# Expert lists without gate fields, gates gathered from a table in DRAM, four lists made ahead and the first expert's rows in halves

**Profile.** How to read it: one execution, slowest core, us unless ns; L and a number is a source line. 1 busy time by engine, 2 the same in 40 slices (tenths; PEclk the granted TensorE clock), 3 DMA queues, 4 the chain that set the end, 5 groups by cost and what they waited for, 6 DMA issues and landing times.

```text
span 302.5 us, 5589 instructions
## 1 busy us (share of the span) xinstructions
PE 249.6 (83%) x1852; PEld 230.2 (76%) x1852; DVE 219.0 (72%) x671; ACT 181.9 (60%) x460; POOL 155.9 (52%) x164
## 2 busy tenths in 40 slices
PE   3999995879999999999611123999999999999980
PEld 3789884758898898899501022999999999999970
DVE  0597998499999888897577776246977879777430
ACT  1558657425564664666567602377879888889630
POOL 5421411588788877864379912325354543433422
PEclk9999999999999999999955555799999999999997
DMA  7999000001711111122286631113568586713113
GB/s 207 338 349 369 10 2 0 0 0 22 295 53 54 38 56 48 37 70 72 86 297 187 231 139 37 35 38 35 189 161 299 101 274 185 187 38 36 17 20 35
DMA packets 17104, 35.12 MB, mean 116 GB/s; under 512 B 2866, under 2 KB 12466, under 8 KB 14900
## 3 DMA queue, kind: packets, MB, share of 16 engines
q1 hardware_dynamic: 14004, 30.57, 29.6%
q0 software_dynamic: 3072, 4.20, 8.5%
HBM read 28.46 MB, written 6.29 MB: 115 GB/s over the span
## 4 chain that ended last, share of the span: by engine, by line
PE 64%; DVE 19%; issue 5%; ACT 3%; DMA 3%; SPq 2%; POOL 2%; DVEq 0%; POOLq 0%; ACTq 0%
PE bank L570 9%; PE bank L684 5%; PE bank L685 5%; PE bank L686 5%; PE attended L553 5%; PE bank L667 4%; PE bank L669 4%; PE bank L668 4%; DVE hits L943 3%; PE bank L561 2%; PE bank L621 2%; PE bank L544 2%; PE bank L535 2%; PE bank L537 2%; PE bank L536 2%
## 5 line engine op out<-in xcount | busy, mean ns | idle before, releaser
L1381 POOL DMA_INDIRECT out_dram<-ys,idx x16 | 27.8, 1737 | 38.0 <-ACT ys L1269 35.9
L1060 DVE TENSOR_TENSOR hm_lo<-hm,hm_hi 128x512 fp32r<-128x512 f32 x32 | 22.0, 691 | 25.2 <-ACT hm_hi L1260 23.5
L1369 POOL DMA_INDIRECT xe<-xn_rows,idx x16 | 18.7, 1169 | 38.0 <-PE attended L649 15.6
L684 PE MATMUL bank<-w_lo,hm_hi 128*128 128x256 f32 x128 | 37.5, 293 | 0.5 <-DVE hm_lo L1060 0.5
L685 PE MATMUL bank<-w_hi,hm_hi 128*128 128x256 f32 x128 | 36.2, 283 | 0.0
L686 PE MATMUL bank<-w_hi,hm_lo 128*128 128x256 f32 x128 | 36.2, 283 | 0.0
L1178 ACT ACTIVATE qT<-bank 128x512 f32<-128x512 f32 x16 | 9.6, 597 | 34.6 <-PE bank L544 34.6
L570 PE MATMUL bank<-wo,oT 128*128 128x256 f32 x128 | 30.3, 380 | 0.0
L667 PE MATMUL bank<-xeT_lo,w_hi 128*128 128x256 f32 x96 | 27.5, 286 | 0.0
L668 PE MATMUL bank<-xeT_hi,w_hi 128*128 128x256 f32 x96 | 27.4, 285 | 0.0
L669 PE MATMUL bank<-xeT_hi,w_lo 128*128 128x256 f32 x96 | 27.3, 285 | 0.0
(11 more groups left out here) (207 smaller groups left out, 819.7 us busy)
## 6 DMA issues: line engine op xcount, KB each, us to landing
w<-in_w1T_dram SPq DMA_DIRECT2D x4, 1024.0 KB, 5.0
w<-in_w2T_dram SPq DMA_DIRECT2D x4, 1024.0 KB, 7.0
w_odd<-in_w1T_dram SPq DMA_DIRECT2D x4, 1024.0 KB, 5.0
w_odd<-in_w2T_dram SPq DMA_DIRECT2D x4, 1024.0 KB, 6.1
w<-in_xT_dram SPq DMA_DIRECT2D x4, 512.0 KB, 8.2
xs<-in_x_dram SPq DMA_DIRECT2D x4, 512.0 KB, 9.0
out_dram<-x SPq DMA_DIRECT2D x16, 128.0 KB, 1.7
xn_rows<-xn SPq DMA_DIRECT2D x16, 128.0 KB, 1.7
```

What stands on the lines that cost most here:

```text
L684: pe.matmul(Y[s][:, 0:H], hm_hi[:, f, col], w2_lo[:, p, f, :], start=(f == 0), stop=False)
L1060: dve.tensor_tensor(hm_lo[:, 2 * g:2 * g + 2, :], hm[:, 2 * g:2 * g + 2, :], hm_hi[:, 2 * g:2 * g + 2, :].bitcast(F32), ALU.subtract).then ...
L1381: pool.indirect_dma_start(out_rows, bass.IndirectOffsetOnAxis(ap=idx[:, e, s:s + 1].bitcast(U32), axis=0), ys[:, p, s, :], None, compute_o ...
```

**Timings so far.**

| | before |
|---|---|
| median of 3 runs | 306.33 us (305.68 to 306.77) |
| the profiled execution's own time | 304.63 us |
| its span | 302.5 us |
| mean granted clock | 0.927 |
| busy: PE, DVE, ACT, POOL | 249.6, 219.0, 181.9, 155.9 us |
| PE in the chain that ended last | 64% |

**Computes.**

```python
probs = jax.nn.softmax(xn @ router_w.T + router_b, axis=-1)
gates, idx = jax.lax.top_k(probs.T, cap)           # cap = 2048 // 8 = 256 tokens per expert
xe = xn[idx]
hmid = gelu(jnp.einsum('ech,efh->ecf', xe, fc1_w) + fc1_b[:, None, :])
ye = jnp.einsum('ecf,ehf->ech', hmid, fc2_w) + fc2_b[:, None, :]
weighted = (ye * gates[..., None]).reshape(-1, h)
out = jnp.zeros((T, h)).at[idx.reshape(-1)].add(weighted)
gate_sums = jnp.zeros((T, 1)).at[idx.reshape(-1)].add(gates.reshape(-1, 1))
out = out / jnp.maximum(gate_sums, 1e-09)
```

**Modification.** The lists carry token numbers alone (4 columns). The gates go as rows of 8 experts into a table in DRAM (2048 x 8), and for each expert two indirect DMAs fetch the gate rows of its tokens, of which ScalarE takes one column. Slots are signed: negative for the first half, positive for the second, unselected ones far away; `column` is the absolute value. The one-hots of expert 0 are made in two halves. The lists of experts 0 to 3 are made before expert 0's first product, with three PSUM places in turn, those of 4 to 7 behind the first products of experts 0 to 3. The rows of expert 0 are transposed and split by halves. Between these steps TensorE runs matmuls whose output nobody reads (`keep_busy`: 10 in all, 128x512 in bfloat16). The gate arithmetic stands after three of the lists.

```diff
+        gate_rows = sb("gates", [P, NT, E])
         slotcol = sb("slotcol", [P, P, NT], BF16)
-        late_half = sb("late_half", [P, P])
         column = sb("column", [P, P], BF16)
-        gate3 = sb("gate3", [P, ET, 3], BF16)
-        entry = sb("entry", [P, ET, 4 + 6], BF16)
-        fields = sb("fields", [P, 2, NT, 4 + 6], BF16)
-        ge = sb("ge", [P, E, CS])
+        entry = sb("entry", [P, ET, 4], BF16)
+        ge = sb("ge", [P, E, CS, E])
...
+        AHEAD = 4
...
+        SEL_SLOT = 5
+        SEL_COLUMN = 6
+        XE_FIRST = bank[1], bank[6]
+        def list_bank(e):
+            return bank[7] if e in (1, 3) else bank[0]
...
-            for e in range(1, E):
+            for e in range(1, 4):
+                w_load(e)
+            sp.wait_ge(s_gates, 1)
+            sp.dma_start(gate_dram.rearrange("(t q) e -> q t e", q=P), gate_rows[:]).then_inc(s_gate_rows, 16)
+            for e in range(4, E):
...
+            def lists(e, p):
+                if e == 0:
+                    pe.wait_ge(s_oh_half, 1)
+                    pe.wait_ge(s_entry, 2)
+                else:
+                    pe.wait_ge(s_oh, e + 1)
+                    pe.wait_ge(s_entry, 4)
+                at_least(pe, s_idx, e if e >= AHEAD else e - 1)
                 for t in range(NT):
-                    mm = pe.matmul(LIST[:, cols], onehot[:, p, :, t], fields[:, p, t, cols],
+                    if e == 0 and t == NT // 2:
+                        pe.wait_ge(s_oh, 1)
+                    mm = pe.matmul(list_bank(e)[:, 0:4], onehot[:, p, :, t], entry[:, e * NT + t, :],
                                    start=(t == 0), stop=(t == NT - 1))
                 mm.then_inc(s_il, 1)
-            def lists(e, p, r):
-                pe.wait_ge(s_oh, 2 * e + 2)
-                if e == 0:
-                    pe.wait_ge(s_taken, 1)
-                    listing(0, 0, slice(4, 10))
-                    return
-                pe.wait_ge(s_ge, e)
-                listing(e, p, slice(0, 10))
...
+            def first_turn(s):
+                pe.wait_ge(s_xe_first[s], 16)
+                for k in range(KH):
+                    mm = pe.transpose(XE_FIRST[s][:, k * P:(k + 1) * P], xe[:, 0, s, k * P:(k + 1) * P], ident)
+                mm.then_inc(s_xeT_first if s == 0 else s_xeT, 1)
+            def keep_busy(n):
+                for _ in range(n):
+                    pe.matmul(bank[4][:, :], identb, constb[:]
...
-            first_lists()
-            xe_turn(0, 0, 0)
-            lists(0, 0, 0)
-            lists(1, 1, 0)
+            lists(0, 0)
+            keep_busy(3)
+            for e in range(1, AHEAD):
+                lists(e, e % 2)
+            keep_busy(2)
+            first_turn(0)
+            keep_busy(2)
+            first_turn(1)
+            keep_busy(3)
             for e in range(E - 1):
                 p, r = e % 2, e // 2
                 first(e, p, r)
-                if e + 2 < E:
-                    lists(e + 2, p, r + 1)
+                if e + AHEAD < E:
+                    lists(e + AHEAD, p)
...
-            dve.scalar_tensor_tensor(out=slot[:], in0=slotg[:], scalar=FAR, in1=slote[:],
+            dve.scalar_tensor_tensor(out=slot[:], in0=slotg[:], scalar=FAR - P + 0.5, in1=slote[:],
                                      op0=ALU.add, op1=ALU.add).then_inc(s_sel, 1)
-            dve.wait_ge(s_sel, 5)
-            dve.tensor_scalar(late_half[:], slot[:], P - 0.5, None, ALU.is_gt).then_inc(s_sel, 1)
-            dve.wait_ge(s_sel, 6)
-            dve.scalar_tensor_tensor(out=column[:], in0=late_half[:], scalar=-float(P), in1=slot[:],
-                                     op0=ALU.mult, op1=ALU.add).then_inc(s_sel, 1)
-            late_of = late_half[:].unsqueeze(2)
-            dve.tensor_tensor(entry[:, 0:NT, 2:4], tokid[:, 0:NT, :], late_of[:, 0:NT, :].to_broadcast([P, NT, 2]),
-                              ALU.mult).then_inc(s_entry, 1)
-            def one_hots(e, p, r):
+            dve.wait_ge(s_sel, SEL_SLOT)
+            dve.scalar_tensor_tensor(out=column[:], in0=slot[:], scalar=-1.0, in1=slot[:], op0=ALU.mult, op1=ALU.max)\
+               .then_inc(s_sel, 1)
+            def entries(some):
+                n = some.stop - some.start
+                of = slot[:, some].unsqueeze(2).to_broadcast([P, n, 2])
+                dve.scalar_tensor_tensor(out=entry[:, some, 0:2], in0=of, scalar=0.0, in1=tokid[:, some, :],
+                                         op0=ALU.is_lt, op1=ALU.mult).then_inc(s_entry, 1)
+                dve.scalar_tensor_tensor(out=entry[:, some, 2:4], in0=of, scalar=0.0, in1=tokid[:, some, :],
+                                         op0=ALU.is_gt, op1=ALU.mult).then_inc(s_entry, 1)
+            def one_hots(e, p):
                 at_least(dve, s_il, e - 1)
                 dve.tensor_tensor(onehot[:, p], column[:, e * NT:(e + 1) * NT].unsqueeze(1).to_broadcast([P, P, NT]),
                                   slotcol[:], ALU.is_equal).then_inc(s_oh, 1)
...
-            flat = gate[:].rearrange("q e t -> q (e t)")
-            dve.scalar_tensor_tensor(out=flat, in0=slot[:], scalar=CAP - 0.5,
+            def take_list(e):
+                dve.wait_ge(s_il, e + 1)
+                with nc.allow_low_precision("sums of two integers below 2048"):
+                    dve.tensor_reduce(idx[:, e, :], list_bank(e)[:, 0:4].rearrange("q (s f) -> q s f", f=2), AX.X,
+                                      ALU.add).then_inc(s_idx, 1)
+            entries(slice(0, NT))
+            dve.wait_ge(s_sel, SEL_COLUMN)
+            for h in range(2):
+                some = slice(h * NT // 2, (h + 1) * NT // 2)
+                dve.tensor_tensor(onehot[:, 0, :, some], column[:, some].unsqueeze(1).to_broadcast([P, P, NT // 2]),
+                                  slotcol[:, :, some], ALU.is_equal).then_inc(s_oh_half if h == 0 else s_oh, 1)
+            entries(slice(NT, ET))
+            take_list(0)
+            one_hots(1, 1)
+            one_hots(2, 0)
+            take_list(1)
+            one_hots(3, 1)
+            take_list(2)
+            dve.scalar_tensor_tensor(out=gate[:].rearrange("q e t -> q (e t)"), in0=slot[:], scalar=float(P),
                                      in1=prob[:].rearrange("q e t -> q (e t)"),
                                      op0=ALU.is_lt, op1=ALU.mult).then_inc(s_sel, 1)
-            dve.wait_ge(s_sel, 8)
+            dve.wait_ge(s_sel, SEL_COLUMN + 1)
             dve.tensor_reduce(gsum[:], gate[:].rearrange(by_tile), AX.X, ALU.add).then_inc(s_sel, 1)
...
+            take_list(3)
+            dve.wait_ge(s_sel, SEL_COLUMN + 2)
             dve.tensor_scalar(gsum[:], gsum[:], 1e-9 * SHRINK, None, ALU.max).then_inc(s_sel, 1)
+            dve.wait_ge(s_sel, SEL_COLUMN + 3)
             dve.reciprocal(grec[:], gsum[:]).then_inc(s_sel, 1)
-            dve.wait_ge(s_sel, 11)
-            dve.tensor_tensor(gate[:], gate[:], grec[:].unsqueeze(1).to_broadcast([P, E, NT]), ALU.mult)\
-               .then_inc(s_sel, 1)
-            dve.wait_ge(s_sel, 12)
-            dve.tensor_copy(gate3[:, :, 0], flat).then_inc(s_sel, 1)
-            dve.wait_ge(s_sel, 13)
-            dve.tensor_tensor(gres[:], flat, gate3[:, :, 0], ALU.subtract).then_inc(s_sel, 1)
-            dve.wait_ge(s_sel, 14)
-            dve.tensor_copy(gate3[:, :, 1], gres[:]).then_inc(s_sel, 1)
-            dve.wait_ge(s_sel, 15)
-            dve.tensor_tensor(gate3[:, :, 2], gres[:], gate3[:, :, 1], ALU.subtract).then_inc(s_sel, 1)
-            dve.wait_ge(s_sel, 16)
...
-            dve.wait_ge(s_entry, 6)
...
+            def first_low():
+                for s in range(CS):
+                    if s == 0:
+                        dve.wait_ge(s_xeh_first, 1)
+                    else:
+                        dve.wait_ge(s_xeh, 1)
+                    half = slice(s * P, (s + 1) * P)
+                    for k in range(KH):
+                        ins = dve.scalar_tensor_tensor(out=xeT_lo[:, k, half], in0=XE_FIRST[s][:, k * P:(k + 1) * P],
+                                                       scalar=nw[:, k:k + 1], in1=xeT_hi[:, k, half].bitcast(F32),
+                                                       op0=ALU.mult, op1=ALU.subtract)
+                        if s == 1:
+                            ins.then_inc(s_xes, 1)
...
-            take_fields(0, 0, 0)
-            one_hots(1, 1, 0)
-            take_fields(1, 1, 0)
-            xe_low(0, 0, 0)
-            take_lists(0, 0, 0)
-            take_lists(1, 1, 0)
+            first_low()
             for e in range(E):
                 p, r = e % 2, e // 2
-                ahead = e + 2 < E
+                ahead = e + AHEAD < E
                 if e:
                     add_bias(0, e - 1, 1 - p, (e - 1) // 2)
                     add_bias(1, e - 1, 1 - p, (e - 1) // 2)
                 if ahead:
-                    one_hots(e + 2, p, r + 1)
-                    take_fields(e + 2, p, r + 1)
+                    one_hots(e + AHEAD, p)
```

(124 more changed lines are left out.)

**Forecast.** TensorE, never resting from expert 0's first product on, was taken as the bound. Terms of 2.4, 1.7 and 2.3 us made 6.4 us, less 0.2 us for gathers: 306.3 - 6.2 = 300.1 us, range 298.3 to 303.0 us.

**After the run.** The kernel now needs 1.3% less time.

| | before | changed |
|---|---|---|
| median | 306.25 us (305.68 to 306.77, 4 runs) | 302.43 us (302.08 to 302.59, 4 runs) |
| ratio, 95% interval | | 0.9874 (0.9854 to 0.9894) |
| profiled execution, its span | 304.63 us, 302.5 us | 302.59 us, 300.8 us |
| GpSimd busy | 155.9 us | 173.4 us |

The median falls by 3.8 us; 6.2 us were forecast.

What follows compares the result with a forecast made beforehand.

Steps and rivals of the forecast that it cites:

- the three terms of the gain: Earlier start of expert 0's first product 2.4 us, earlier high clock 1.7 us, two fewer lists among the products 2.3 us.
- A start 2.4 us earlier: Before expert 0's first product: gather some 0.7 us earlier, halved rows about 0.7 us, list and wait gone; taken as 2.4 us.
- some tenths: At expert 0's gather: one-hots made beside it may slow its issue by some tenths of a us, counted against the start.
- The high clock by the first product, 1.7 us: On TensorE, nearly dense from 178.8 us on: high clock by the first product instead of 3.5 us at half speed; 1.7 us.
- Two lists out of the product stage, 2.3 us: On TensorE among the products: four lists of 1.15 us instead of six, saving 2.3 us.
- I take off 0.2 us for GpSimd's 16 more gathers, which fit in its idle time: On GpSimd, busy 5.90 of 14 us: 16 more gathers fit its idle time; 0.2 us deducted from the 6.4 us gain.
- The strongest way to slower, late gate rows that hold the weighing: ScalarE's weighing waits for late gate rows, holding bias and next second product; 1 us for each of 7 experts, giving 307 us.

**Why the gain was 3.8 us and not 6.2 us.**

The forecast was 300.1 us with a range of 298.3 to 303.0 us; the kernel took 302.43 us. The direction and the three terms of the gain were right in kind; the gain was forecast too large by 2.4 us, 1.1 us of it by a cost at the end of the program that the forecast left out, and 0.75 us by the start. The main cause of the gain is that TensorE, which hardly rests from the first expert product to the last, begins them 1.65 us earlier, has the full clock from their start, and has two lists fewer among them; together 5.35 us to the last matmul. Of that 1.3 us is lost at the very end, where GpSimd closes the program with a DRAIN of 3.98 instead of 2.67 us. The times in the steps below are distances in single traces, mostly from the slots, that is, from the start of the VectorE step that makes `slot`.

1. *A start 2.4 us earlier.* The first product of expert 0 started 11.76 instead of 13.41 us after the slots: 1.65 us. The first gather was issued 0.8 us earlier (0.7 us forecast). Yet the last row of expert 0 landed 9.24 us after the slots, against 9.20 us before: nothing was gained up to there. What was mis-sized is the cost of work in the gather's shadow, put down as "some tenths". One-hots beside the gather stretched the issue of its second half from 1.17 to 2.01 us; with only two lists made ahead it took 1.08 us. The kernel before had shown the price, at the gather of expert 1 beside the one-hot of expert 2, 1.75 us against 0.95 us for the next one:

```profile
190.12 1.21 DVE L988 TENSOR_TENSOR onehot<-column,slotcol 128x2048 bf16<-128x2048 bf16 x1
...
190.40 1.75 POOL L1369 DMA_INDIRECT xe<-xn_rows,idx  x1 [6.65 <-DVE idx L1045]
...
192.46 0.95 POOL L1369 DMA_INDIRECT xe<-xn_rows,idx  x1 [0.30 <-issue]
```

The Trainium skill, page "SBUF — State Buffer", section "Who interferes with whom", says that a VectorE instruction with two SBUF inputs contends with a GpSimd instruction that reads SBUF; the one-hot comparison has two such inputs, and the trace agrees: the slow issue at 184.18 us ran beside a one-hot of 1.22 us. The same section reports a probe in which `tensor_tensor`, the operation of the one-hot, did not hold up DMAs; here it did, and the measurement decides. The whole gain came behind the landing: 1.15 us from the list that had stood between split and product, and 1.0 us from the halves (transposes of 0.64 instead of 1.12 us, and 1.30 instead of 1.85 us from their end to the end of the split). Against that, TensorE was busy with two idle matmuls (187.63 us, 1.06 us) when the second half landed, and its transposes began 0.5 us late: without the idle matmuls the product started after 11.31 and 11.36 us, 0.4 us earlier.

2. *The high clock by the first product, 1.7 us.* Right in the trace: the clock was at 0.50 for 3.6 us of the product before and for 0.07 us now. That is 1.6 us, at the 0.44 us for each us of low clock that the kernel without idle matmuls shows (4.11 us of it made the stretch to the last matmul 1.82 us longer). The idle matmuls have a part in it: without them the clock rose 4.1 and 3.3 us into the product. But the point scatters: -1.0 to 1.1 us in four traces of the changed kernel or variants that alter only the gate gathers, and 4.3 us in a trace of the kernel with expert 0's rows not in halves, although that one has the idle matmuls. Net of the later start that they cause, the idle matmuls were worth 1.0 and 1.4 us in the traces and 0.5 us in medians on one chip; with the 0.4 us of later start added back, 0.9 us in the medians for the clock. Those medians do not settle it, as single runs of the changed kernel took 300.44 to 303.24 us. In the traces most of the clock term hangs on the idle matmuls; the run times neither confirm nor exclude it.

3. *Two lists out of the product stage, 2.3 us.* About 2.1 us: the stretch from the first product to the last matmul became 3.70 us shorter (104.21 to 100.51 us), of which the clock has 1.6 us. The 1.15 us of a row overlap with their neighbours; in the chain a list is 1.00 us. Putting two back, by making two lists ahead instead of four, lengthened that stretch by 2.2 us after the same correction for the clock.

4. *"I take off 0.2 us for GpSimd's 16 more gathers, which fit in its idle time".* This is the step that failed. They do fit among the products: without them the last matmul came no earlier (112.73 against 112.27 us from the slots). But each indirect DMA adds 82 ns to GpSimd's closing DRAIN, behind the last scatter where nothing hides it. It took 2.673 us with 32 of them (the kernel before, and the changed kernel with its gate gathers taken out), 3.980 us with 48, and 5.287 us with 64 (every gate gather done twice). That is 1.31 us, paid by a part of the program that the forecast did not look at.

5. *The strongest way to slower, late gate rows that hold the weighing.* It did not come: ahead of its weighing ScalarE waited 8.2 us in all for VectorE to add the bias, the same as before the change, and the trace shows no wait of the weighing for the gates.

The sum: 1.65 + 1.6 + 2.1 = 5.35 us, less 1.31 us, is 4.04 us, as in the traces from the slots to the end, beside 3.8 us between the medians. The first trace of before had its slots at 176.38 us and the changed kernel's at 178.72 us; a second trace of the kernel before had them at 178.66 us and one of the changed kernel at 176.61 us, so this is scatter and no cost of the change.

What stays open: whether the run times bear out the single prices, since against the kernel before on the same chip the kernels with the gate gathers doubled, without idle matmuls and with two lists ahead came to 0.9874, 0.9875 and 0.9868, hardly different from the changed kernel's 0.9874; how much of the clock term belongs to the idle matmuls on average over runs, and how much halving the first rows is worth in time. Undoing the halves made the first product 0.57 us later in the trace, and the clock's scatter covered the rest.

**What to carry to other kernels.**

Moving work off the busiest engine onto indirect DMAs of GpSimd can be free where it stands and still cost at the end of the program: count the DMAs and look at what follows the last of them to the end of the span. Work put into the shadow of a gather should not be of the kind that slows its issue, nor sit on the engine that must take up what lands; the price of the first stood in a row of the trace of before. And when two traces are compared, measure from an event just ahead of the change, since here the common part alone differed by 2 us between runs of one kernel.

**What the runs showed of the hardware.**

- GpSimd's closing drain grew by 1.307 us for every 16 indirect DMAs that the program had issued, in two steps of equal size (2.673, 3.980 and 5.287 us for 32, 48 and 64), whether their results were used or not. The straight line through the three leaves 0.06 us for none, which is an estimate. All of these DMAs move 128 rows each, so a price by DMA and one by row are not told apart.
- What stretches the issue of an indirect DMA is a one-hot comparison (128x2048, 1.22 us) that already runs when the issue begins, and by somewhat less than what is left of it: with 1.15 us left the issue took 2.01 instead of 1.08 us, with 0.92 us left 1.73 instead of 0.94 us, with 0.21 us left 1.29 instead of 1.22 us. Of the seven issues during which one began, six took 0.94 to 0.95 us and the seventh was past 1.2 us by then; one of the six, in the kernel with expert 0's rows not in halves:

```profile
191.28 0.94 POOL L1362 DMA_INDIRECT xe<-xn_rows,idx  x1 [0.31 <-issue]
191.53 1.22 DVE L1010 TENSOR_TENSOR onehot<-column,slotcol 128x2048 bf16<-128x2048 bf16 x1
```

- At 50 to 55 us TensorE is busy for only 2.5 to 3.5 us of the 5, and from 52 to 54 us on the granted clock fell to 0.50 in some executions and not in others. Without such a fall the slots came at 176.4 and 176.6 us (one trace of either kernel), with one of 3.4 us at 177.8 to 178.7 us, with one of 6.8 us at 179.3 to 179.7 us. It shows in the window of 45 to 62 us of the changed kernel, with a clock of 1.00 in its second trace and of 0.90 in its first:

```profile
45.00:62.00 17.00, 13.07 (x72) 10.74 (x71) 11.49 (x31) 9.24 (x31) 6.79 (x7) 1.00 0.00 0
```

```profile
45.00:62.00 17.00, 13.88 (x72) 11.55 (x71) 10.07 (x31) 9.04 (x31) 4.94 (x6) 0.90 0.00 0
```
